# Second sets of PSUM banks for the first and last units of a three-stage transformer layer, with new instruction orders at both ends

## The diff under test

Every entry of the bank table becomes a pair. The first stage and the norms, q, k and v take the first of it up to unit 8 (`s > EARLY` picks the second, which is the table of before), and attention, router and experts take the second of it from unit 46 on (`>= LATE`).

```diff
+EARLY, LATE = 8, 46
-        W1_B = 5
-        W2_B = ((5, 4), (7, 4), (6, 0), (2, 3))
-        W2L_B = 5
-        W3_B = 7
-        CTR_B = 6
-        XT_B = 1
-        U_B = 2
-        Q_B = 1
-        KV_B = (2, 4)
...
-        H1_B = ((7, 0), (5, 1), (3, 0))
-        H2_B = ((6, 4), (5, 1), (3, 0))
-        EO_B = 6
-        OUT_B = 3
+        W1_B = (5, 5)
+        W2_B = (((5, 3), (7, 4), (6, 0), (2, 3)), ((5, 4), (7, 4), (6, 0), (2, 3)))
+        W2L_B = (0, 5)
+        W3_B = (7, 7)
+        CTR_B = (0, 6)
+        XT_B = (1, 1)
+        U_B = (4, 2)
+        Q_B = (6, 1)
+        KV_B = ((4, 1), (2, 4))
...
+        H1_B = (((7, 0), (5, 1), (3, 0)), ((7, 0), (5, 1), (2, 3)))
+        H2_B = (((6, 4), (5, 1), (3, 0)), ((6, 4), (5, 1), (3, 0)))
+        EO_B = (6, 6)
+        OUT_B = (3, 5)
```

All other banks stay as they were. The waits of TensorE follow the new readers of a bank, as here for w1:

```diff
                     if s == 1:
                         pass
+                    elif 2 <= s <= 9:
+                        pe.wait_ge(th_set, UNITS * (s - 2) + 2)
                     else:
                         pe.wait_ge(th_set, UNITS * (s - 1))
```

The orders of all engines are written anew for units 1 to 13 of the first stage (and what runs beside them) and from step 51 to the end; the loop for steps 16 to 51 is as it was. One unit of TensorE's head and a part of its tail:

```diff
-            w3(4, 4); w1(5, 2); w1(5, 3); center_a(4); w1(5, 4); kv_outer(3); w2(5, 0); tokens_a(4); w2(5, 1)
-            w2(5, 2); w2(5, 3); w3(5, 0); w3(5, 1); channels_u(4); w3(5, 2); q_prod(4); w2(5, 4); kv_prod(4)
-            w3(5, 3); w1(6, 0); w1(6, 1); w3(5, 4); w1(6, 2); w1(6, 3); center_a(5); w1(6, 4); kv_outer(4); w2(6, 0)
+            w1(5, 2); w1(5, 3); center_a(4); w1(5, 4); kv_outer(3); w2(5, 0); tokens_a(4); w2(5, 1); w2(5, 2)
+            w2(5, 3); w1(6, 0); w1(6, 1); w3(5, 0); channels_u(4); w3(5, 1); q_prod(4); w2(5, 4); w3(5, 2); w3(5, 3)
+            kv_prod(4); w3(5, 4); w1(6, 2); w1(6, 3); center_a(5); w1(6, 4); kv_outer(4); tokens_a(5); w2(6, 0)
...
-            expert_h1(49, 0); expert_out(48, 2); gates_channels(49)
-            expert_bias(48); out_tokens(47); att_channels(51); expert_h1(49, 1); out_proj(51); channels_y(50)
-            router(50); logits(50); expert_h2(49, 0); expert_h2(49, 1); expert_h1(49, 2); expert_h2(49, 2)
+            expert_h1(49, 0)
+            gates_channels(49); expert_out(48, 2); att_channels(51); expert_bias(48); out_proj(51); channels_y(50)
+            out_tokens(47); router(50); expert_h1(49, 1); logits(50); expert_h2(49, 0); out_tokens(48)
+            expert_h1(49, 2); expert_h2(49, 1); expert_h2(49, 2); expert_out(49, 0); expert_out(49, 1)
```

More of the change, by code:

```diff
@@ L371, in w1 @@
                     for img in range(2):
-                        pe.matmul(by_tile(bank(W1_B, p0=64 * img, p1=64 * img + 64)), cst("w1", 4 * C)[half(1 - img)],
+                        pe.matmul(by_tile(bank(W1_B[s > EARLY], p0=64 * img, p1=64 * img + 64)), cst("w1", 4 * C)[half(1 - img)],
                                   x_view(s, UNITS - 1)[half(1 - img)], start=False, stop=True).then_inc(w1_done, 1)
@@ L391, in w2 @@
                     if s == 1:
-                        pe.wait_ge(th_set, UNITS * (s - 1) + 2)
-                    elif 2 <= s <= 10:
+                        pass
+                    elif s == 2 or 4 <= s <= 8:
+                        pe.wait_ge(v_set, 2 * (s - 2) + 2)
+                        pe.wait_ge(kf_set, 2 * (s - 2) + 2)
+                        pe.wait_ge(h_set, s - 1)
+                    elif s == 3:
+                        pe.wait_ge(kf_set, 2 * (s - 2) + 2)
+                        pe.wait_ge(nk_set, 2 * (s - 2) + 2)
+                        pe.wait_ge(h_set, s - 1)
+                    elif 9 <= s <= 10:
                         pe.wait_ge(th_set, UNITS * (s - 1) + 2)
@@ L430, in w2 @@
                     for img in range(2):
-                        pe.matmul(bank(W2_B[m][img]), cst("w2", m * P, (m + 1) * P)[half(img)], h1[half(img), :],
+                        pe.matmul(bank(W2_B[s > EARLY][m][img]), cst("w2", m * P, (m + 1) * P)[half(img)], h1[half(img), :],
                                   start=True, stop=True).then_inc(s_done, 1)
@@ L434, in w2 @@
                     for img in range(2):
-                        pe.matmul(ps[half(1 - img), W2L_B, 0:N], cst("w2", 4 * P)[half(img)], h1[half(img), :],
+                        pe.matmul(ps[half(1 - img), W2L_B[s > EARLY], 0:N], cst("w2", 4 * P)[half(img)], h1[half(img), :],
                                   start=True, stop=True).then_inc(s_done, 1)
@@ L448, in w3 @@
                     if m < 4:
-                        pe.matmul(bank(W3_B, p0=64 * img, p1=64 * img + 64), w3_half[:, m * C:(m + 1) * C],
+                        pe.matmul(bank(W3_B[s > EARLY], p0=64 * img, p1=64 * img + 64), w3_half[:, m * C:(m + 1) * C],
                                   gated[u % 4][:, :], start=(m == 0), stop=False).then_inc(w3_done, 1)
                     else:
-                        pe.matmul(bank(W3_B, p0=64 * img, p1=64 * img + 64), w3_half[half(1 - img), 4 * C:],
+                        pe.matmul(bank(W3_B[s > EARLY], p0=64 * img, p1=64 * img + 64), w3_half[half(1 - img), 4 * C:],
                                   gated[0][half(1 - img), :], start=False, stop=True).then_inc(w3_done, 1)
@@ L477, in center_a @@
                     pass
-                elif 1 <= r <= 10:
+                elif 1 <= r <= 8:
+                    pe.wait_ge(th_set, UNITS * r)
+                elif r == 9:
+                    pe.wait_ge(qf_set, r)
+                    pe.wait_ge(nq_set, r)
+                elif r == 10:
                     pe.wait_ge(th_set, UNITS * (r - 1) + 6)
@@ L515, in q_prod @@
                 for img in range(2):
-                    pe.matmul(ps[half(img), Q_B, 0:nt * tw], wq_n[half(img), :], u_a[half(img), 0:nt * tw], start=True,
+                    pe.matmul(ps[half(img), Q_B[r > EARLY], 0:nt * tw], wq_n[half(img), :], u_a[half(img), 0:nt * tw], start=True,
                               stop=True).then_inc(q_done, 1)
@@ L522, in kv_prod @@
                 pe.wait_ge(u_set, r + 1)
-                if r <= 9:
+                if r <= 8:
+                    pe.wait_ge(xt_set, r + 1)
+                elif r == 9:
                     pe.wait_ge(th_set, UNITS * r + 4)
+                elif r == 55:
+                    pe.wait_ge(gh_set, E * (r - 10) + 2)
+                    pe.wait_ge(f1_set, E * (r - 9))
                 else:
@@ L537, in kv_outer @@
                 pe.wait_ge(kf_set, 2 * r + 2)
-                if r == 4 or 50 <= r <= 51:
+                if r <= 7:
+                    pe.wait_ge(th_set, UNITS * r + 8)
+                elif r == 8 or 11 <= r <= 12 or r == 55:
+                    pe.wait_ge(h2_set, r - 6)
+                elif r == 10:
+                    pe.wait_ge(th_set, UNITS * (r + 1) + 8)
+                elif r == 52:
+                    pe.wait_ge(att_set, 2 * (r - 6))
+                    pe.wait_ge(clsatt_set, (r - 7) // CHUNKS + 1)
+                elif r == 54:
                     pe.wait_ge(kf_set, 2 * r + 2)
                     pe.wait_ge(nk_set, 2 * r + 2)
[L541 to L545, removed]
                 else:
@@ L550, in kv_outer @@
                     for img in range(2):
[L551 removed]
+                        mm = pe.matmul(ps[half(img), KVO_B[r > EARLY], 0:C + 1], k_tok[0:tw, img, k, :], v_tok[0:tw, img, k, :],
                                        start=(k == 0), stop=(k == nt - 1))
@@ L561, in attention @@
                 pe.wait_ge(kvm_set, i + 1)
-                if 4 <= t <= 6 or 46 <= t <= 47 or t == 49:
+                if t == 1:
+                    pe.wait_ge(v_set, 2 * (t + 6) + 2)
+                    pe.wait_ge(kf_set, 2 * (t + 6) + 2)
+                    pe.wait_ge(kvsum_set, t + 7)
+                elif t == 2:
+                    pe.wait_ge(kf_set, 2 * (t + 6) + 2)
+                    pe.wait_ge(nk_set, 2 * (t + 6) + 2)
+                    pe.wait_ge(th_set, UNITS * (t + 6) + 8)
+                elif 4 <= t <= 6 or t == 46 or t == 49:
                     pe.wait_ge(v_set, 2 * (t + 6) + 2)
@@ L697, in gates_channels @@
                 for k in range(nt):
-                    mm = pe.transpose(bank(GT_B)[:, k * tw:(k + 1) * tw], g_all[0:tw, P * k:P * (k + 1)],
+                    mm = pe.transpose(bank(GT_B[f >= LATE])[:, k * tw:(k + 1) * tw], g_all[0:tw, P * k:P * (k + 1)],
                                       ident[0:tw, 0:tw])
@@ L728, in expert_h1 @@
                         pe.wait_ge(gh_set, E * (f - 2) + 4)
-                    elif f >= 55:
+                    elif f == 54:
+                        pe.wait_ge(att_set, 2 * (f + 2))
+                        pe.wait_ge(clsatt_set, (f + 1) // CHUNKS + 1)
+                        pe.wait_ge(outt_set, f - 1)
+                    elif 55 <= f <= 56:
                         pe.wait_ge(gh_set, E * (f - 2) + 4)
+                    elif f == 57:
+                        pe.wait_ge(gh_set, E * (f - 2) + 4)
+                        pe.wait_ge(outt_set, f - 2)
                     else:
@@ L747, in expert_h1 @@
                 for img in range(2):
```

(57 more changed lines are left out.)

1118 lines of the change are left out of this document (570 added, 548 removed).

## What the kernel has to compute

```python
t = unfold3x3(x)                                   # [b, 3136, 64*9]
h1 = relu(t @ W1 + b1)
s = sigmoid(h1 @ W2 + b2)                          # a gate for each of the 9 offsets
h = concat([cls_tok, (t * s) @ W3 + b3])           # 3137 tokens of 64

# linear attention on the normed tokens, 8 heads of 8
u = rmsnorm(layernorm(h)); q, k, v = split(u @ w_qkv); q, k = elu(q) + 1, elu(k) + 1
kv = einsum('bnhd,bnhm->bhdm', k, v)               # sums over all tokens of an image
a = layernorm(h) + (q @ kv / (q @ sum(k))) @ w_out + b_out
h = h + a + rmsnorm(a)

# mixture of 6 experts, top 2, all experts computed
y = layernorm(h)
gates = top-2 softmax(relu(y @ rw1 + rb1) @ rw2 + rb2)
out = h + sum_e gates[e] * (relu(relu(y @ ew1[e] + eb1[e]) @ ew2[e] + eb2[e]) @ ew3[e] + eb3[e])
```

## Baseline

| | |
|---|---|
| median of three runs (lowest, highest) | 1674.43 us (1672.06, 1681.03) |
| the profiled execution | 1675.92 us, its span 1674.1 us |
| mean granted TensorE clock | 0.979 of full speed |
| TensorE busy | 1577.1 us (94%) |
| DVE busy | 1311.7 us (78%) |
| ScalarE busy | 988.7 us (59%) |
| GpSimd busy | 780.2 us (47%) |
| the chain that ended last | TensorE 76%, DVE 8%, issue 8% |

### Its profile

One profiled execution on the slowest core, in us unless ns is written; L12 is line 12 of the kernel. 1 busy time (PEld: TensorE's weight loads), 2 busy tenths in 40 slices (PEclk: granted clock), 3 DMA queues, 4 the chain that ended last, 5 costly groups with the idle time before them and its releaser, 6 DMA issues.

```text
span 1674.1 us, 37623 instructions
## 1 busy us (share of the span) xinstructions
PE 1577.1 (94%) x12481; PEld 738.5 (44%) x12481; DVE 1311.7 (78%) x3461; ACT 988.7 (59%) x2044; POOL 780.2 (47%) x574
## 2 busy tenths in 40 slices
PE   7999899999999999999999999999999999887776
PEld 2333444454444445444544444444444444333332
DVE  3455877888888888888888888888888788867764
ACT  3666566666666666665766666665656565533332
POOL 1212654545544454545445454545555454544440
PEclk9999999999999999999999999999999999988887
DMA  3212324243525344352534344352525342333242
GB/s 129 92 61 62 88 73 130 79 118 92 140 74 136 89 121 113 98 136 75 139 83 127 93 118 109 102 132 78 140 71 139 101 109 71 79 73 76 65 101 52
DMA packets 77181, 165.81 MB, mean 99 GB/s; under 512 B 6048, under 2 KB 62272, under 8 KB 76992
## 3 DMA queue, kind: packets, MB, share of 16 engines
q1 hardware_dynamic: 76992, 163.42, 36.7%
HBM read 149.34 MB, written 14.05 MB: 98 GB/s over the span
## 4 chain that ended last, share of the span: by engine, by line
PE 76%; DVE 8%; issue 8%; POOL 4%; ACT 3%; DMA 2%; DVEq 0%; SPq 0%; ACTq 0%; POOLq 0%
PE ps L431 10%; PE ps L449 8%; PE ps L368 8%; PE ps L748 7%; PE ps L787 7%; PE ps L812 6%; PE ps L467 4%; PE ps L582 3%; PE ps L620 3%; PE ps L483 3%; PE ps L529 3%; PE ps L516 2%; PE ps L797 2%; PE ps L698 2%; PE ps L642 2%
## 5 line engine op out<-in xcount | busy, mean ns | idle before, releaser
L1387 DVE SCALAR_TENSOR_TENSOR gated<-th,x_tile 128x448 f32<-128x448 f32 x504 | 314.6, 640 | 54.7 <-ACT th L979 50.5
L979 ACT ACTIVATE th<-ps,b_half 128x448 f32<-128x448 f32 x504 | 294.1, 640 | 41.9 <-PE ps L435 17.7
L1128 ACT ACTIVATE f<-ps,packed 128x448 f32<-128x448 f32 (+1 forms) x342 | 208.2, 633 | 75.4 <-PE ps L748 73.1
L1705 DVE SCALAR_TENSOR_TENSOR gh<-ps,eb_neg,gate_sp 128x448 f32<-128x448 f32 (+1 forms) x342 | 218.2, 667 | 33.6 <-PE ps L787 20.0
L431 PE MATMUL ps<-h,packed 64*128 64x448 f32 x896 | 210.4, 567 | 11.9 <-ACT th L979 7.2
L449 PE MATMUL ps<-gated,w_half 128*64 128x448 f32 x896 | 204.3, 553 | 2.2 <-DVE gated L1387 2.2
L368 PE MATMUL ps<-x_tile,packed 128*64 128x448 f32 x896 | 191.3, 548 | 7.2 <-DMA x_tile<-x_rows 7.0
L1282 POOL TENSOR_TENSOR hn_b<-xt_ring,rstd_ring 112x512 f32<-112x512 f32 x56 | 59.7, 1065 | 277.2 <-DVE h L1527 271.1
L812 PE MATMUL ps<-gh,packed 128*64 128x448 f32 (+1 forms) x684 | 166.5, 568 | 15.8 <-DVE gh L1705 15.1
L1259 POOL TENSOR_TENSOR rstd_b<-var_b,exponent 112x8 f32<-112x8 f32 (+1 forms) x57 | 93.0, 1631 | 177.3 <-DVE var_b L1582 177.1
L748 PE MATMUL ps<-y,packed 64*128 64x448 f32 (+1 forms) x684 | 170.3, 576 | 1.9 <-DVE g_logit L1622 1.0
(11 more groups left out here) (142 smaller groups left out, 3110.7 us busy)
## 6 DMA issues: line engine op xcount, KB each, us to landing
gate_sp<-gates_d SPq DMA_DIRECT2D x112, 672.0 KB, 8.0
x_tile<-x_rows SPq DMA_DIRECT2D x56, 672.0 KB, 7.8
x_tile<-x_rows SPq DMA_DIRECT2D x56, 560.0 KB, 6.4
out<-out_t SPq DMA_DIRECT2D x56, 224.0 KB, 5.6
gates_d<-gates_c SPq DMA_DIRECT2D x112, 10.5 KB
packed<-pack SPq DMA_DIRECT2D x1, 748.0 KB, 9.4
packed<-pack SPq DMA_DIRECT2D x1, 448.0 KB, 5.9
packed<-pack SPq DMA_DIRECT2D x1, 365.0 KB, 3.0
```

Source lines behind the costliest of these rows:

```text
L979: act.activation(th[(u + s) % 4][:, :], bank(W2L_B if u == UNITS - 1 else W2_B[m][u % 2]), ACT.Tanh, bias=b2_half[:, m:m + 1], scale=0.5). ...
L1128: act.activation(f1[j % 4][:, 0:n], bank(H1_B[j // 2][j % 2], n), ACT.Relu, bias=cst("eb1")[:, j // 2:j // 2 + 1]).then_inc(f1_set, 1)
L1387: dve.scalar_tensor_tensor(by_tile(gated[u % 4][:, :]), by_tile(th[(u + s) % 4][:, :]), 1.0, x_view(s, u), ALU.add, ALU.mult).then_inc(gat ...
L1705: dve.scalar_tensor_tensor(gh[j % 4][:, 0:n], bank(H2_B[j // 2][j % 2], n), eb2_neg[:, j:j + 1], gate_sp[f % 2][:, j % 2 * (E // 2) + j // ...
```

## Forecast, written ahead of the run

The prediction took TensorE to bound the kernel, with only the idle time of both ends open to the change. 1674.4 - 7 (head) - 5 (tail) = 1662.4 us; it predicted 1663 us, range 1651 to 1676.

## Timing with the edit

New time over old: 0.9951, so close to no change.

Over 20 runs each the changed kernel takes 1667.07 us (1664.01 to 1673.14) against 1675.12 us (1671.51 to 1681.29) before: ratio 0.9951, 95% interval 0.9939 to 0.9963, so 8.2 us or 0.49% faster. The profiled execution took 1665.02 us, its span is 1663.2 us, 10.9 us less than before; its mean clock is 0.984 against 0.979.

What follows compares the result with a forecast made beforehand.

Steps and rivals of the forecast that it cites:

- the 0.5%: Whole kernel: faster by over 0.5% was given 0.58, within 0.5% 0.32, slower 0.10.
- I expect 7 of the 19.8 us back: Head, 25 to 220 us: w1 of the next unit fills w2's waits for tanh and h, saving 7 us of TensorE idle.
- banks of their own: Head: q, u and centre products get separate banks, helping w1 run between w2 and w3; part of the 7 us.
- Together 5 us: Tail, 1450 to 1640 us: new banks hide about half of f's 9.6 us wait and a little of the others.
- the 9.6 us for f: Tail: expert products' wait for ScalarE's f, about half to be hidden by making the next h1 before the last h2 is eaten.
- the way to the other side: Tail order puts TensorE behind later gh or gates, costing 6 us; head waits only move; about 1679 us, slower given 0.10.
- The granted clock ... I leave at nothing: Tail clock, 0.87 before: denser work may raise or lower it; counted as no change in time.

## Review

### Why the prediction was right in its sum and wrong in its parts

The time lies in the forecast range (1651 to 1676 us), and the direction is right: 8.2 us faster against 12 forecast. The range says little, as the unchanged kernel's 1675.12 us lies in it too, and the 0.49% lie just below the 0.5% on which the prediction set most of its chances. The parts are not as forecast, and that their sum came near is luck: a gain that was put too small and a loss that was taken for a gain made up for each other.

The stretches below are counted by a marker: the start of h1, the write of the first stage's hidden values, once for each unit on ScalarE.

**The main cause, shown:** in the first eight units w1 of the next unit now runs between w2 and w3 of the present one, where TensorE used to wait for ScalarE. Bank 5 makes it possible, since the ninth gate product no longer lies in it. The way from unit 1 to unit 16 shrank from 327.1 to 315.2 us. With the head's banks and orders alone, the tail as before, it is 315.1 us. With that one move taken back, and new banks and all other orders kept, it is 327.0 us (at most 1.8 us of that by a lower clock), and the kernel takes 1675.27 us against 1673.89. With the new banks under the old orders it is 326.9 us. So the banks bring nothing without the move, and the other new orders next to nothing: a free bank lets a product start earlier, and an order must put a product there that has its input. That the move needs the bank is read from the table, and no run shows it; there is also no bank more than before, as both tables use all eight and only deal them out in another way.

**"I expect 7 of the 19.8 us back" in the head: too small.** It was 11.9 us, and with the head alone the kernel was 9.9 us faster (0.9941, 0.9925 to 0.9958), in runs whose clock was somewhat lower. The mechanism was the right one. The sum took the two largest waits of w2, 9.5 us, less something for what comes back behind DVE. The step that failed is to price a move by the waits of the line that it fills: w1 now also stands in front of w3 and channels_u, which so come when their inputs are ready, and nearly all of their waits went too (before, channels_u waited 2.0 us for th and w3 3.6 us for the gate products, between units 1 and 16). When the move is taken back under the new banks, channels_u waits 7.9 us for u_tok and w3 3.0 us for th; with it, u_tok costs 1.2 us. One of the two waits was also misread: the `h` that w2 waited for is h1, its own input, and not the output h that shares bank 7. Of that wait, 4.3 us from unit 1 to 16, 2.9 are left. And the q, u and centre products did not get "banks of their own": each shares its new bank with another product of the same unit.

**"Together 5 us" in the tail: the wrong sign.** With the tail alone the kernel was 5.2 us slower (1.0031, 1.0019 to 1.0044). Of the 9.6 us for f, H1's third pair in banks 2 and 3 was to hide about half; the wait fell by 1.6 us. The new banks do help, since the same orders with the old ones are 8.0 us slower, though a part of that goes with a lower clock. What failed is the step from there to a gain: the rest of the new order was taken to be level with the old. It isn't. From unit 49 to unit 56 the marker comes 3.4 us later (197.3 against 193.9 us; 197.5 with the tail alone), and behind that TensorE waits 21.4 us for gh instead of 13.8 and is idle for 63.5 us instead of 56.1. With the new orders kept only up to unit 56, the wait for gh is 14.9 us, and the result of unit 48 still comes 2.5 us later than with the old tail at the same clock. So the loss has two parts: some 2.5 us arise up to unit 56, and the longer wait for gh comes with the orders behind it (with them and the old banks it is 21.5 us). The times alone can't tell the parts apart: that kernel was 9.9 us faster (0.9941, 0.9922 to 0.9959), as much as with the old tail. This is the case that the prediction named as the way to the other side, "a later gh ... costs 6 us"; it came true in the tail, but not in the head, for which the case expected no gain. Which of the moves makes gh late was not settled: the orders of the engines hang together, and no single engine's order was put back.

**"The granted clock ... I leave at nothing"** was fair for the difference but not for the range. Runs of the same program differ by up to 9 us, and the longer ones have the lower mean clock: of the 20 runs the shortest, 1664.0 us, had 0.984 and the longest, 1673.1 us, had 0.977. That is as much as the whole change brings. It also bears on the sum: the two ends measured alone come to 4.7 us faster and not 8.2, and the runs of the whole change had a mean clock of 0.982, those of the head alone 0.976. Whether the new orders raise the clock or these executions happened to have it is open.

### What to carry to other kernels

Count a change of banks and the order that uses it as one change: free the bank that the earliest ready product needs, then put that product in front of the wait, and expect nothing of the bank alone. Price such a move by the idle time of the whole stretch, as the waits behind it go as well, and cut a change of two ends in two before its sum is believed. Where a hand-written order is long, follow one write per unit as a marker through both traces; here the head's gain came out as 11.9 and 12.0 us in two kernels whose run times spread over 6 and 9 us. But read the clock of the stretch beside it: where it was 0.91 for 20 us, an unchanged head took 1.4 us longer.

### What the runs showed of the hardware

One and the same tail takes different times by its granted clock. Two kernels, one with the head's banks and orders alone and one the same without the earlier w1, have the same instructions from unit 49 on and took the same time from its h1 to that of unit 56 (193.8 and 193.9 us). Here are the 39 us that begin 221 us behind h1 of unit 49, and the 180 us behind them. In the 39 us the clock of the first is 0.91:

```profile
1437.20:1476.20 39.00, 31.15 (x252) 14.60 (x248) 27.69 (x82) 17.83 (x38) 16.45 (x13) 0.91 0.39 85
1476.20:1656.20 180.00, 140.73 (x839) 58.55 (x839) 118.42 (x344) 53.39 (x111) 71.61 (x61) 0.79 0.34 73
```

and that of the second 1.00:

```profile
1447.50:1486.50 39.00, 29.95 (x266) 14.02 (x262) 30.05 (x88) 17.99 (x38) 19.09 (x15) 1.00 0.40 85
1486.50:1666.50 180.00, 138.76 (x891) 58.20 (x891) 118.98 (x348) 54.40 (x116) 69.08 (x59) 0.83 0.35 76
```

From h1 of unit 49 to the end the first took 449.4 us and the second 442.8: 6.6 us apart for one and the same tail. The clock of the first is lower in both stretches, and the second has the larger share of the difference. In the 221 us before, TensorE was busy 215.4 us in both, at 1.00, its level of 2.4 GHz; in the 39 us it was busy 31.2 us in the first kernel, whose clock fell at times to the level of 1.2 GHz, and 30.0 us in the second, whose clock did not fall.

The Trainium skill, on its page "TensorE: Matmul & The Clock Gate", section "What's actually happening", states that the throttled clock is the default which activity releases, and that the time one kernel spends at it differs from run to run, by the phase of a window that runs free of the kernel. The page tells this of a kernel's start; the traces here show such a spread at its end, where TensorE is less busy.

Other banks alone brought nothing in the head (326.9 against 327.1 us). The same page, section "HAM oscillation — how this bites in real kernels", says of another kernel that double-buffering PSUM "gave no further gain". The case here is only near to that, as the same eight banks were dealt out anew, and it agrees for the head; in the tail, under orders made for them, the kernel with the old banks was 8.0 us slower.
